# Two filling passes of TensorE in each step of a recurrence instead of three

## The edit

One constant: each step that had three filling passes has two. The steps that copy in a part of the drive, the last step, and the eight passes ahead of the loop are as they were.

```diff
     zrow_b = zrow[:].bitcast(BF16)
-    BUSY = 3
+    BUSY = 2
     z = area("z", [P, KD, B], 12288)
```

## What the kernel has to compute

```python
inp   = ret @ Wi.T + bi
gate  = sigmoid(inp @ Wg.T + bg)
drive = inp @ Bm.T + (inp - gate * inp) @ A.T
state = 0
for t in range(128):                     # all 16 sequences at once
    z     = gate[t] * state
    state = tanh(drive[t] + z @ A.T)     # A is 256 x 256
    out[t] = state
x = x + out @ Wo.T + bo
```

## The kernel as it stood

| | |
|---|---|
| median of 3 executions | 2217.21 us |
| lowest, highest | 2211.37, 2223.7 us |
| the profiled execution: time, span | 2225.48 us, 2223.7 us |
| its mean granted TensorE clock | 0.88 of 2.4 GHz |
| TensorE matmuls busy | 1770.8 us, 80% of the span |
| weight loads / VectorE / ScalarE / GpSimd busy | 59% / 47% / 32% / 23% |
| the filling matmuls, line 1153 | 93.2 us busy in all |
| the state matmuls, line 1148 | 82.5 us busy in all |
| idle of VectorE before line 1286, of ScalarE before line 1227 | 147.0 us, 136.2 us |

### Its profile

How to read it: one execution, slowest core, us unless ns; L and a number is a source line. 1 busy time by engine, 2 the same in 40 slices (tenths; PEclk the granted TensorE clock), 3 DMA queues, 4 the chain that set the end, 5 groups by cost and what they waited for, 6 DMA issues and landing times.

```text
span 2223.7 us, 33591 instructions
## 1 busy us (share of the span) xinstructions
PE 1770.8 (80%) x12005; PEld 1321.1 (59%) x12075; DVE 1048.7 (47%) x2925; ACT 719.2 (32%) x2332; POOL 517.0 (23%) x481
## 2 busy tenths in 40 slices
PE   6899999998556999756677786156888889988988
PEld 4677777776445555435554554135667667767865
DVE  3655555554333122365511121445667767676432
ACT  2334333333133222222022222122344334433444
POOL 1222222221100000132566666101111221121110
PEclk9999999999766999968798888556898999999999
DMA  5000000000112000030067786400000000000001
GB/s 229 24 5 6 6 6 6 1 1 1 39 48 92 1 2 2 1 104 19 0 169 210 193 215 138 176 17 15 13 15 8 10 17 18 1 8 3 4 1 38
DMA packets 71265, 103.49 MB, mean 47 GB/s; under 512 B 13536, under 2 KB 59488, under 8 KB 70112
## 3 DMA queue, kind: packets, MB, share of 16 engines
q1 hardware_dynamic: 58368, 84.18, 11.6%
q0 software_dynamic: 12768, 17.57, 4.3%
HBM read 84.30 MB, written 17.43 MB: 46 GB/s over the span
## 4 chain that ended last, share of the span: by engine, by line
PE 59%; DVE 18%; issue 7%; DMA 6%; ACT 5%; POOL 4%; SPq 0%; DVEq 0%; ACTq 0%; another core or an unknown queue 0%; POOLq 0%
PE bank L1153 4%; PE bank L548 4%; PE bank L1148 3%; DMA space<-normalised_rows,idx_all 3%; PE bank L541 3%; PE bank L2139 3%; PE bank L1528 3%; PE bank L2092 2%; PE bank L2046 2%; PE bank L1514 2%; PE bank L656 2%; PE bank L556 2%; PE bank L2101 2%; PE bank L1124 1%; PE bank L630 1%
## 5 line engine op out<-in xcount | busy, mean ns | idle before, releaser
L2344 POOL TENSOR_TENSOR space<-space 128x512 f32<-128x512 f32 x64 | 66.6, 1041 | 324.7 <-DVE space L2610 324.7
L2270 ACT ACTIVATE space<-space 128x128 f32<-128x128 f32 x256 | 99.8, 395 | 113.6 <-DVE space L2606 113.5
L813 POOL TENSOR_TENSOR space<-space 128x512 f32<-128x512 f32 x64 | 69.1, 1085 | 234.1 <-DVE space L916 233.9
L733 ACT ACTIVATE space<-bank,space 128x128 f32<-128x128 f32 x256 | 90.3, 380 | 96.5 <-DVE space L910 96.5
L1613 POOL DMA_INDIRECT routed_sum<-space,idx_all x64 | 102.6, 1604 | 71.6 <-ACT space L1576 33.1
L1286 DVE TENSOR_TENSOR space<-space 128x16 f32<-128x16 f32 x254 | 37.1, 176 | 147.0 <-ACT space L1227 147.0
L1148 PEld LDWEIGHTS bank<-space,w_even 128*64 128x64 f32 x2048 | 70.0, 137 | 55.9 <-DVE space L1286 55.2
L1153 PE MATMUL bank<-zrow 128*128 128x512 bf16 x334 | 93.2, 382 | 6.7 <-issue 6.7
L1768 DVE TENSOR_TENSOR space<-space,bank 128x192 f32<-128x192 f32 x64 | 22.7, 355 | 155.9 <-ACT space L1567 154.4
L1514 PE MATMUL bank<-space 128*128 128x384 f32 x256 | 91.3, 501 | 0.8 <-ACT space L1559 0.8
L1227 ACT ACTIVATE space<-bank 128x16 f32<-128x16 f32 x256 | 38.5, 184 | 136.2 <-PE bank L1148 136.2
(11 more groups left out here) (396 smaller groups left out, 4278.8 us busy)
## 6 DMA issues: line engine op xcount, KB each, us to landing
space<-in_w_gate_up SPq DMA_DIRECT2D x32, 768.0 KB, 4.8
space<-in_w_down SPq DMA_DIRECT2D x32, 256.0 KB, 5.6
ctxT<-in_ctxT SPq DMA_DIRECT2D x24, 256.0 KB, 2.9
w_even<-in_w_mqa SPq DMA_DIRECT2D x1, 5380.0 KB, 17.0
routed_sum<-zrow SPq DMA_DIRECT2D x2, 2176.0 KB, 11.6
space<-in_w_down SPq DMA_DIRECT2D x32, 128.0 KB, 6.0
space<-routed_sum SPq DMA_DIRECT2D x16, 256.0 KB, 3.4
w_odd<-in_w_spike SPq DMA_DIRECT2D x1, 3253.0 KB, 18.8
```

Of the source, the lines that this page charges most:

```text
L733: last = nc.scalar.activation(prob[:, t % 4, j, :], SC[par][:, j * P:(j + 1) * P], ACT.Exp, bias=sm[:, 0, t % 4, j:j + 1], accum_out=sm[:, ...
L813: nc.gpsimd.tensor_tensor(prob[:, t % 4], prob[:, t % 4], sm[:, 2, t % 4, :].unsqueeze(2).to_broadcast([P, FAN, P]), ALU.mult).then_inc(*d ...
L2270: last = nc.scalar.activation(prob4[:, t % 4, j, :], masked[:, t % 2, j, :], ACT.Exp, bias=sm4[:, 0, t % 4, j:j + 1], accum_out=sm4[:, 1, ...
```

## On the chip

The kernel now needs 1.0% less time.

| | before | with two passes |
|---|---|---|
| median | 2216.35 us (4 executions) | 2192.27 us (4 executions) |
| lowest, highest | 2211.37, 2223.7 us | 2192.01, 2197.39 us |
| ratio to before | | 0.9899, 95% interval 0.987 to 0.9929 |
| the profiled execution: time, span | 2225.48, 2223.7 us | 2192.01, 2190.2 us |
| first to last state weight load of the loop | 746.11 to 916.09, 169.98 us | 746.79 to 890.25, 143.46 us |

What follows compares the result with a forecast made beforehand. TensorE was taken to bound the recurrence at 1.33 us per step; one filling pass fewer saves 0.22 us in each of 123 steps, 27 us, so 2217 - 27 = 2190 us, range 2183 to 2208.

Steps and rivals of the forecast that it cites:

- 0.22 us between the starts of two passes: Filling passes in the loop: one fewer saves 0.22 us per step, 27 us over 123 steps.
- no new wait takes over: Loop step: next state load at 821.22 us, still behind the end of VectorE's products at 821.19; step 1.11 us.
- the clock holds: Loop with two passes: granted clock expected to stay at 1.00, the 2.4 GHz level.
- the fall of the clock: Loop clock falls to 0.50; for half the steps, 39 us more, some 2256 us; chance of over 0.5% slower 0.14.
- The reason given for expecting 1.00: Loop clock: TensorE has no real gap in the shorter 1.11 us step either, so 1.00 expected.
- The price in the prediction: Loop at clock 0.50: doubled TensorE work, a step of about 2.2 us; mean 1.65 us if for half the steps.

## Afterwards

### Why the prediction was right

**The main cause.** The step was set by what TensorE had queued, not by the exchange with ScalarE and VectorE. In the trace of the kernel before, VectorE's products for the next step ended at 821.19 us, but TensorE took up the state only at 821.44, behind the third pass of zeros, begun at 821.13: the queued pass held up the state product. One pass of 512 columns fewer shortened the loop by 26.52 us in 123 steps, 0.2156 us each. That it is the columns is shown, not only argued: three passes of 342 columns, about as many columns as two of 512 (1026 and 1024), gave a loop of 143.87 us against 143.46 with two wide ones and 169.98 with three.

The Trainium skill, page "TensorE: Matmul & The Clock Gate", section "Wait — 56ns, not 53.3ns?", gives the start-to-start time of back-to-back matmuls at the upper level as columns over 2.4 GHz plus some 2.5 ns, 215.7 ns for 512 columns. The 0.2156 us per pass agrees. By the same rule three passes of 342 columns take some 4 ns more than two of 512, an estimate of 0.4 us over 123 steps; the trace shows 0.41 us.

**The size.** The prediction read 0.22 us between the starts of two passes, multiplied by 123 steps, and got 27 us and 2190 us. The loop gave 26.52 us, the median fell by 24.1 us, and it is 2192.27 us. The rounding of 0.2156 to 0.22 is 0.5 us of the miss. The other 2.4 us can't come from the loop as traced, and lie within what the rest of the program varies by: the code before and behind the loop is the same in all kernels, yet the part behind the loop's last state load took 1307.6 us before (2223.7 - 916.09), 1300.0 us with the change (2190.2 - 890.25), 1312.0 us with three narrow passes (2189.9 - 877.94) and 1310.2 us with two of 400 columns (2174.3 - 864.15). So the spans of the two profiled executions differ by 33.5 us, of which only 26.5 belong to the change. The part ahead of the loop varies too, and with the clock: the loop began at 746.11 us before and at 746.79 with two passes, where the granted clock from 600 us to the loop was 0.72, and at 734.07 and 732.05 us with three of 342 columns and two of 400, where it was 0.83 and 0.84. What sets this was not tried.

**That no new wait takes over.** The prediction said the next state product would still start behind the end of VectorE's products, 0.03 us behind both. That held: with two passes the products ended at 824.25 + 0.29 = 824.54 us and the next state load began at 824.57. There was more room than the prediction gave, since the program lets TensorE begin on the first of the two products alone. With no pass at all and the clock still high a step took 1.02 us. With two passes the loop took 143.46 us; without the four steps that copy the drive (1.63 us each: 756.74 to 758.37 us before, 755.70 to 757.33 with two passes), that is (143.46 - 6.52) / 123 = 1.11 us. So 0.09 us of filling per step still lay on TensorE's path. Two passes of 400 columns used this up: a step of 1.02 us, the loop another 11.36 us shorter. Fewer columns bring no more, as there the exchange between the engines sets the step: with one pass of 512, while the clock was high, it was 1.02 us as well.

**That the clock holds.** The prediction gave the fall of the clock as the strongest way to a slower kernel, because wide work falls from 50% to 40% of a step. With two passes the granted clock was 1.00 for all 144 us of the loop, and the kernel was faster. The danger was real one pass further on: with one pass per step the clock stood at 0.50 from 752 us to the loop's end, a step took 1.51 us, and the kernel 2249.21 us against 2220.85 for the kernel with three on the same chip. With none it was 0.50 too, a step took 1.32 us, and the kernel 2230.38 us. The reason given for expecting 1.00, that TensorE has no real gap, did not carry the forecast: with one pass TensorE was busy 1.89 of 2 us by the modelled durations, a gap of some 0.06 us in a step, and the clock fell. That two passes stayed on the right side was known from no run, so this step came out right in part by luck. The price in the prediction, a step of about 2.2 us at the lower level with two passes, was never seen. What the kernels with one pass and with none show speaks against its doubling: at the lower level the weight loads of the state product grew from 0.55 to 0.94 us, 1.7 times, while a product of VectorE kept its 0.175 us.

### What to carry to other kernels

Filler queued behind a step's work is free only up to the moment at which the next real input is ready, since TensorE here took up the state only behind the queued passes; find that moment by the chain without the filler (here 1.02 us), and count what reaches past it. Fillers that hold the clock are a balance with a cliff on one side: three passes wasted 0.31 us per step, two 0.09 us, and with one the clock fell, which made the loop 52.6 us longer than with two (196.05 against 143.46 us). Tune such filler by its width as well as by its number, and look at the granted clock of the very stretch after each change.

### What the runs showed of the hardware

The clock fell with TensorE never idle for long: with one pass the windows show 1.89 of 2 us busy just before it went from 1.00 to 0.50, and it did not rise again while TensorE showed busy 160.00 of 160 us at 0.50. These shares rest on modelled durations. A busy share of 100% at the lower level was thus no sign that the clock would come back.

At the lower clock, taking the last pass away made the kernel faster: with one pass it lost 28.4 us to the kernel before on the same chip (2249.21 against 2220.85), without any only 9.5 us (2230.38 against 2220.85), of which the loop accounts for 3.3 us (173.31 against 169.98). Once the clock had fallen, a pass was only a cost: 1.51 us a step against 1.32.
